# The macaron block in another static order: plan durations from the trace's pitch, leads in place of ranks

## The chip, the cores and the metric

The kernel runs on one core of one Trainium2 chip. The metric is the device time of one execution in microseconds (us), as the median of several runs; less is better. One profiled execution gives the trace. Times in the trace count from its first instruction.

## The reference

The input is 16 sequences of 512 tokens with 256 features in float32. The block is "macaron": half a feed-forward, attention, half a feed-forward, each on a layer norm without weights and each added to its input.

```
x = x + 0.5 * ffn(layernorm(x))
x = x + attn(layernorm(x))
x = x + 0.5 * ffn(layernorm(x))
```

The feed-forward is a mixture of 16 experts of width 128 and one shared expert of width 256. A router scores each token with a sigmoid, keeps 2 of 4 groups of experts by the sum of the two best scores in a group, and takes the 4 best experts of those. Each expert computes silu(x G) * (x U), then a down projection, and the four results are summed with normalised weights times 2.5.

The attention has 16 heads of 16 features. Q and K go through two linear layers with a gelu between and a softplus behind; V and a gate go through one layer and a gelu. There is no softmax: out = (q (k v) * scale + v) / (q sum(k) * scale + 256), times the gate, then a projection. So the product of k and v is a small matrix for each head.

## The kernel before, in words

**Pieces and engines.** The whole computation is cut into some seventy kinds of pieces; a piece runs on one engine and is named by kind and key: `("norm", r)` for routing r, `("proj", (n, i))` for sequence n. There are 32 routings: r = 0 to 15 are the first feed-forward of the sixteen sequences, r = 16 to 31 the second.

**Routing** of r: mean and variance (`stats`, VectorE), their root (`rootR`, GpSimd), `norm` (ScalarE), a split of the normed rows into a high and a low float16 part (`xs_hi` on ScalarE, `xs_lo` on VectorE), a transpose (`turnR`, TensorE), its eviction (`xtf_hi`, `xtf_lo`, ScalarE), `logits` (TensorE, lines L993 to L995), `sigmoid` (ScalarE), and on VectorE `scores`, `groups`, `experts`, `slots`, `weights`, with one small matmul piece, `rank`, between. Then GpSimd scatters the rows of each token to the regions of its four experts in a DRAM buffer `xd` (`scatter`, L1478, 16 indirect DMAs for a sequence).

**Stages and units.** The routings are grouped in six stages, of 4, 6 and 6 sequences in the first feed-forward and 5, 5 and 4 in the second. Once a stage's rows are scattered, a table of tiles is counted on VectorE (`count_big` to `table`), and its rows come back as pairs of tiles: `xload` (SP, a transposing DMA, L967) brings 512 rows, in two parts of 256 or in four of 128 ("quad"), each part with its own expert. TensorE works in units: a `gate` and an `up` of 512 columns (each row of three matmuls, high x high, high x low, low x high), between them `silu` (ScalarE, L1340) and then `prod` (VectorE, L1732), and two `down` pieces (L1140) into one PSUM bank, which `yev` (ScalarE, L1347) evicts and `ystore` (SP, L976 and L978) writes to DRAM. There are 144 pair units, two shared-expert units for each of the 32 routings (down on L1144), and 32 dense units: the last two routings, 30 and 31, are not scattered; each of the 16 experts runs over all their tokens (`dense_down`, L1155; `dense_sum`, L1754).

**Sums and attention.** When a stage's results are stored, GpSimd gathers them (`gather`, L1492) and VectorE adds them up (`combine`, L1771). Then the attention of the sequence runs, from `statsA` to `residual`, mostly on four "side" PSUM banks, and its result feeds routing 16 + n.

**Weights** are loaded by SP at the start (`wload`), transposed on TensorE (`turn_w`, L1005) and evicted (`w_hi`, `w_copy` on ScalarE, `w_lo` on VectorE).

**The order.** Class `Plan` writes the order of all pieces before the program is built. It is a list planner: it knows for each kind its engine and duration (`WEIGHT`), which pieces must come before, which buffers and banks are free when, a cost for ScalarE's change of function table (`SWITCH`) and a time on the shared DMA resource (`MOVES`). In `put_in_order` it looks at all open pieces, asks `could_begin` for the earliest moment of each (its engine is free, its inputs are there, a bank is free), and puts the smallest. `put` advances the engine's clock, and sets `landed`, the moment at which followers may begin. Each engine's program is then the sequence of its own pieces in that order (`walk`), with semaphore waits. At run time nothing is reordered: a piece that waits holds all that stand behind it on its engine. That goes for the DMA issues of SP and GpSimd too. Which kind of unit TensorE takes next (shared, pair, dense) is chosen in `unit_for`, by the earliest possible start.

Before, the choice in `put_in_order` is by time, with a rank for ties, and three kinds get half a microsecond:

```
first = at - (KEPT if p[0] in self.HELD_FOR else 0.0)
if best is None or (first, self.rank(p)) < best[:2]:
```

Of the kernel before, what the change touches and what calls it, by code (L numbers as in the profile page):

```python
# [7 lines left out]
ACT = mybir.ActivationFunctionType  # L8
# [7 lines left out]
SEQS, TOK, D = 16, 512, 256  # L16
# [31 lines left out]
RING_W = 8  # L48
RING_S = 3
RING_F = 1  # L50
OLDER, PER_SEQ = 0.9, 0.01
LATE, FILL, LAST, SUMS = 1.5, 1.2, 1.6, 1.4
OWN_XTF = 2 * SEQS - 1
RING_P = 3
RING_Y = 6
RING_H = 3
GATES, DOWNS, SIDES = 2, 1, 4
SWITCH = 1.3
KEPT = 0.5
# [54 lines left out]
class Plan:  # L114
# [2 lines left out]


    WEIGHT = dict(
        SP=dict(wload=0.5, load=0.5, store=0.5, zero_rows=1.0, xload=2.6, ystore=0.5),  # L120
        PE=dict(turn_w=0.5, small=0.4, turnR=0.95, logits=0.75, rank=0.25, turn_tab=0.3, gate=1.36, up=1.36, down=0.89, dense_down=0.89,
                turnA=0.95, proj=2.65, second=3.5, gproj=1.36, kv=1.85, z=0.5, apply=1.85, regroup=0.95, out=4.4),
        ACT=dict(small_hi=0.6, w_hi=0.6, w_copy=0.6, norm=2.1, normA=2.1, xs_hi=1.05, xtf_hi=1.03, xtf_lo=1.03, sigmoid=0.9,
                 silu=0.62, yev=0.62, xta_hi=1.2, gelu=2.0, absolute=1.05, exp=2.1, ln=2.1, gate_gelu=1.9, ot=1.6),
        POOL=dict(rootR=1.7, rootA=1.7, scatter=5.1, gather=5.1),
        DVE=dict(small_lo=0.6, w_lo=0.69, group_p=0.5, stats=1.85, xs_lo=1.25, scores=0.8, groups=1.85, experts=2.3,
                 slots=1.5, weights=2.2, count_big=3.0, pick_big=2.4, count_rest=3.2, table_cols=3.6, table=0.3, prod=0.7, shared_sum=0.7, combine=3.3,
                 statsA=1.85, xta_lo=1.4, add_bias=1.4, gate_bias=0.7, finish=1.25,
                 dense_weights=1.6, dense_sum=1.1, kv_mask=0.45, mix=3.0, gate_out=1.45, residual=1.4))
# [8 lines left out]
    ROUTING = ("stats", "norm", "xs_hi", "xs_lo", "turnR", "xtf_hi", "xtf_lo", "logits", "sigmoid", "scores", "groups",  # L138
               "experts", "rank", "slots", "scatter")
    HELD_FOR = ("silu", "prod", "down")  # L140
# [19 lines left out]
    def __init__(self, split, n_ffn):  # L160
        self.engine = {name: e for e, pieces in self.WEIGHT.items() for name in pieces}
        self.weight = {name: w for pieces in self.WEIGHT.values() for name, w in pieces.items()}
        self.free = dict.fromkeys(self.WEIGHT, 0.0)
        self.moved, self.table = 0.0, None
        self.steps, self.count, self.order, self.ended = [], Counter(), {}, {}
        self.begin, self.missing, self.followers, self.open = {}, {}, {}, []
        self.idle = [(b, None, 0, 0.0) for b in range(SIDES)]
        self.banks, self.y_free, self.h_freed_by = {}, {}, {}
        self.rooms = [(i, 0.0) for i in range(RING_X)]
        self.stays, self.stay_count = {}, [0] * RING_X  # L170
        self.halves = [(i, None, 0.0) for i in range(2)]
        self.half_of, self.half_count = {}, [0, 0]
        self.units, self.unit_of_pair, self.evicts = [], {}, []
        self.next_pair = self.next_shared = 0
        self.next_dense = 0, 0
        self.unit_now = {}
        self.stage = stages()
        self.pairs = sum(st["tiles"] for st in self.stage) // 2
        self.tables = unit_tables()
        assert len(self.tables) == self.pairs  # L180
        self.split, self.n_weights, self.n_ffn = split, len(split), n_ffn
        self.lay_out()
        self.put_in_order()
# [214 lines left out]
                best = start, ("dense", DENSE[d], e)  # L398
        return best

    def rank(self, p):

        name, key = p
        if name == "gate" or name == "up":
            unit = self.unit_now[key] if name == "gate" else self.units[key]
            return LATE if unit[0] == "shared" else FILL if unit[0] == "pair" else LAST
        n = key[0] if isinstance(key, tuple) else key
        if name in self.MIDDLE:
            return SUMS if n >= SEQS else OLDER + PER_SEQ * n
        if name in self.ROUTING and n >= SEQS:  # L410
            return OLDER + PER_SEQ * (n - SEQS)
        if name in self.EARLY and key < SEQS:
            return LATE
        return self.RANK.get(name, 1)
# [1455 lines left out]
```

How the kernel before makes its waits and increments, by code:

```python
        def side_is_free(pe, taker, key, b=0):  # L823
            _, freed, n, _ = plan.banks[taker, key][b]
            if freed is not None:
                pe.wait_ge(counts[freed], n)
# [11 lines left out]
        def stay_loaded(engine, stay):  # L838
            engine.wait_ge(xb_loaded[stay[0]], 16 * (stay[1] + 1))
# [1 line left out]
        def stay_stored(engine, stay):  # L841
            engine.wait_ge(xb_stored[stay[0]], 16 * (stay[1] + 1))
# [1 line left out]
        def combined(engine, c):  # L844
            if c in DENSE:
                for b in range(2):
                    engine.wait_ge(dense_done, 2 * (nth("dense_sum", (c, E - 1, b)) + 1))
                return
            engine.wait_ge(comb_done, 8 * (nth("combine", (c, 1)) + 1))
# [30 lines left out]
        def xtf_is_free(act, r):  # L880
            if r == OWN_XTF:
                act.wait_ge(gproj_done, 2 * SEQS)
            elif r >= RING_F:
                act.wait_ge(up_done, xtf_read(r - RING_F))
                act.wait_ge(logits_done, r - RING_F + 1)
# [20 lines left out]
            def wload(n):  # L906
                if n >= RING_W:
                    sp.wait_ge(w_turned, n - RING_W + 1)
                kind, i = groups[n]
                for (a, b), src in weight_dmas(kind, i):
                    dst = staging[n % RING_W][:, a:b]
# [6 lines left out]
            def load(key):  # L918
                slot, before = stay = plan.stays[key]
                kind, n = key
                if before:
                    sp.wait_ge(xb_stored[slot], 16 * before)
                if kind == "R1":
                    src = xview[n]
                else:
```

## Time and profile before

| | |
|---|---|
| device time, median of 3 runs | 1795.66 us (1788.85 to 1799.07) |
| span of the profiled execution | 1789.3 us (6.4 us under the median) |
| TensorE (PE) busy | 1644.5 us, 92%, 12493 matmuls |
| weight loads (PEld) busy | 1255.9 us, 70% |
| VectorE (DVE) busy | 1096.0 us, 61% |
| GpSimd (POOL) busy | 1044.1 us, 58% |
| ScalarE (ACT) busy | 911.5 us, 51% |
| mean granted TensorE clock | 0.979 |
| DMA | 343.39 MB, mean 192 GB/s |

Busy times are unions of the instructions of an engine. In a table by stage the columns are: from and to, length, then for each engine its busy time with the count of its instructions, in the order PE, PEld, DVE, ACT, POOL, then the granted clock of TensorE as a share of 2.4 GHz, the mean busy share of the 16 DMA engines and GB/s. In a list of waits a row reads: the engine, line and tensor that waited, the arrow to what ended the wait, the sum of the waits in us, how many there were, the longest. In a list by time a row reads: start and length in us, engine, line, operation, tensors, shape, count, and in brackets the engine's idle time before it and what ended that.

### The profile page before, as it was taken

How to read it: one execution, taken by the hardware profiler on the slowest of the kernel's cores; microseconds unless marked ns; L12 is line 12 of the kernel's file. 1: busy time of each engine (PE TensorE's matmuls, PEld its weight loads, DVE VectorE, ACT ScalarE, POOL GpSimd, SP SyncE). 2: the span in 40 equal slices, each digit the busy share in tenths (PEclk: the TensorE clock that was granted, in tenths of full speed). 3: DMA queues.
4: the chain of work that ended last, by engine and by line, in shares of the span. 5: the costliest groups of instructions: out<-in, count | busy, mean ns of one | idle time of the engine just before them, and what ended most of it. 6: DMA issues, size and time to landing. Idle time of an engine off the chain costs nothing.

```text
span 1789.3 us, 40015 instructions
## 1 busy us (share of the span) xinstructions
PE 1644.5 (92%) x12493; PEld 1255.9 (70%) x12493; DVE 1096.0 (61%) x3414; ACT 911.5 (51%) x1387; POOL 1044.1 (58%) x1186
## 2 busy tenths in 40 slices
PE   5767999989999998999999999999999999898998
PEld 3534767767777777777777777787787787676565
DVE  4875465665565656757645655755555776344787
ACT  6323434435675565675656656656566656332111
POOL 3477674677736557737346446355366676644673
PEclk9988999999999999999999999999999999999999
DMA  9637989899856776869467678588478799998552
GB/s 298 227 127 194 224 242 218 239 259 232 215 134 184 191 166 186 192 146 228 111 170 200 162 159 205 113 185 193 129 198 189 188 266 210 244 227 227 150 168 80
DMA packets 502897, 343.39 MB, mean 192 GB/s; under 512 B 333591, under 2 KB 471982, under 8 KB 502702
## 3 DMA queue, kind: packets, MB, share of 16 engines
q1 hardware_dynamic: 456434, 214.92, 49.6%
q0 software_dynamic: 46080, 125.89, 25.1%
q8 instruction: 117, 1.92, 0.5%
q14 instruction: 78, 0.64, 0.1%
q10 hardware_dynamic: 188, 0.03, 0.0%
HBM read 96.37 MB, written 168.82 MB: 148 GB/s over the span
## 4 chain that ended last, share of the span: by engine, by line
PE 47%; POOL 20%; issue 10%; DVE 8%; SPq 6%; DMA 6%; ACT 3%; DVEq 0%; POOLq 0%; ACTq 0%
POOL xd L1478 11%; PE bank L1140 8%; POOL yg L1492 7%; PE bank L993 6%; PE bank L995 5%; PE bank L994 5%; PE bank L1193 5%; SPq L967 4%; PE bank L1155 3%; DMA yg<-yd,idx 3%; PE bank L1144 2%; DVE xb L1771 2%; PE bank L1083 2%; PE bank L1084 2%; PE bank L1088 2%
## 5 line engine op out<-in xcount | busy, mean ns | idle before, releaser
L1478 POOL DMA_INDIRECT xd<-xs,idx x480 | 481.0, 1002 | 448.7 <-DVE idx L1629 165.9
L1492 POOL DMA_INDIRECT yg<-yd,idx x480 | 479.4, 999 | 211.5 <-issue 151.4
L993 PE MATMUL bank<-xtp,gu_hi 128*128 128x128 f16 (+1 forms) x1728 | 369.4, 240 | 26.3 <-DMA xtp<-xd 16.2
L994 PE MATMUL bank<-xtp,gu_hi 128*128 128x128 f16 (+1 forms) x1728 | 368.3, 239 | 0.0
L995 PE MATMUL bank<-xtp,gu_lo 128*128 128x128 f16 (+1 forms) x1728 | 367.0, 239 | 0.0
L1732 DVE SCALAR_TENSOR_TENSOR h<-bank,h 128x512 f32<-128x512 f32 x240 | 165.5, 689 | 277.2 <-PE bank L995 187.6
L1140 PE MATMUL bank<-dn,h 128*128 x1152 | 309.6, 392 | 19.7 <-ACT ybuf L1347 10.0
L1347 ACT ACTIVATE ybuf<-bank 128x512 f32<-128x512 f32 x288 | 171.4, 595 | 293.5 <-PE bank L1140 272.1
L1340 ACT ACTIVATE h<-bank 128x512 f32<-128x512 f32 x240 | 142.2, 597 | 303.7 <-PE bank L1088 161.4
L1140 PEld LDWEIGHTS bank<-dn,h 128*128 128x128 f32 x1152 | 203.7, 192 | 65.3 <-issue 39.7
L1771 DVE SCALAR_TENSOR_TENSOR xb<-yg,comb,xb 128x256 f32<-128x256 f32 x480 | 195.3, 477 | 79.1 <-DMA yg<-yd,idx 78.9
L993 PEld LDWEIGHTS bank<-xtp,gu_hi 128*128 x1728 | 170.1, 98 | 54.8 <-issue 35.2
L994 PEld LDWEIGHTS bank<-xtp,gu_hi 128*128 x1728 | 170.8, 99 | 26.3 <-issue 0.3
L995 PEld LDWEIGHTS bank<-xtp,gu_lo 128*128 x1728 | 170.4, 99 | 7.8
L1144 PE MATMUL bank<-dn,h 128*128 128x256 f32 x512 | 127.0, 391 | 28.4 <-DVE h L1732 15.6
L1083 PE MATMUL bank<-xtf,gu_hi 128*128 128x512 f16 x312 | 121.1, 388 | 13.1 <-ACT xtf L1321 7.0
L1144 PEld LDWEIGHTS bank<-dn,h 128*128 128x128 f32 x512 | 93.1, 191 | 48.5 <-DVE h L1732 23.3
L1084 PE MATMUL bank<-xtf,gu_hi 128*128 128x512 f16 x312 | 121.1, 388 | 0.0
L1193 PE MATMUL bank<-at,act 128*128 128x256 f32 x512 | 117.0, 382 | 0.0
L1193 PEld LDWEIGHTS bank<-at,act 128*128 128x128 f32 x512 | 95.5, 190 | 13.1 <-issue 0.2
L1088 PE MATMUL bank<-xtf,gu_lo 128*128 128x512 f16 x312 | 94.7, 386 | 0.2 <-issue 0.2
L1295 ACT ACTIVATE xn<-xb,shift,rstd 128x256 f32<-128x256 f32 x128 | 66.3, 590 | 45.2 <-POOL shift L1462 29.4
(240 smaller groups left out, 2791.2 us busy)
## 6 DMA issues: line engine op xcount, KB each, us to landing
yd<-ybuf SPq DMA_DIRECT2D x144, 256.0 KB
yd<-ybuf SPq DMA_DIRECT2D x288, 128.0 KB
xr<-xb SPq DMA_DIRECT2D x30, 512.0 KB, 3.9
xb<-xr SPq DMA_DIRECT2D x30, 512.0 KB, 5.3
xb<-in_attn_x_dram SPq DMA_DIRECT2D x16, 512.0 KB, 5.0
out_dram<-xb SPq DMA_DIRECT2D x16, 512.0 KB, 2.8
xd<-xs,idx POOLq DMA_INDIRECT x480
yg<-yd,idx POOLq DMA_INDIRECT x480
```

Of the source, the lines that this page charges most:

```text
L993: pe.matmul(out_ap, a_hi, b_hi, start=(i == 0), stop=False)
L994: pe.matmul(out_ap, a_hi, b_lo, start=False, stop=False)
L995: last = pe.matmul(out_ap, a_lo, b_hi, start=False, stop=(i == n - 1 and not more))
L1083: pe.matmul(ps[:], gu_hi[:, e, m, k], rows_t[:, 0, k], start=(k == 0), stop=False)
L1140: last = pe.matmul(dst, h[:, g % RING_H, c], w, start=True, stop=True)
L1144: last = pe.matmul(dst, h[:, (g - 1 + s) % RING_H, c], dn[:, E + s, :], start=(s == 0), stop=(s == SHARED - 1))
L1193: last = pe.matmul(dst, act32[:, i, k, t * P:(t + 1) * P], at2[:, (K2, Q2)[i], k], start=(k == 0), stop=(k == KT - 1))
L1347: act.activation(flat(ybuf[:, t % RING_Y]), down_ps[k % DOWNS][:], ACT.Copy).then_inc(yev_done, 1)
L1478: pool.indirect_dma_start(out=xd[buffer_of[q]][:, :], out_offset=bass.IndirectOffsetOnAxis(ap=idx[:, r % SEQS, t, k:k + 1], axis=0), in_=x ...
L1492: pool.indirect_dma_start(out=yg[:, half, t % 2, j].bitcast(U32), out_offset=None, in_=yd[buffer_of[q]][:, :], in_offset=bass.IndirectOffs ...
L1732: dve.scalar_tensor_tensor(out=h[:, g % RING_H], in0=up_ps[:], scalar=INV_W, in1=h[:, g % RING_H], op0=ALU.mult, op1=ALU.mult).then_inc(pr ...
L1771: dve.scalar_tensor_tensor(out=part, in0=yg[:, half, par, j], scalar=comb[:, c % SEQS, t, j:j + 1], in1=part, op0=ALU.mult, op1=ALU.add).t ...
```

## The change

Nothing is added to or removed from the program; the pieces are put in another order, and the buffers, banks and waits that follow from the order change with it. What changes in `Plan`:

- All durations in `WEIGHT` are replaced. Most fall by 2 to 10%, some by more (`gelu` 2.0 to 1.15, `gate_gelu` 1.9 to 1.05, `sigmoid` 0.9 to 0.2, `pick_big` 2.4 to 1.7, `table_cols` 3.6 to 2.6), a few rise (`small_hi` 0.6 to 1.5, `count_rest` 3.2 to 3.65, `xload` 2.6 to 2.75).
- The engines start at 2.6 us (SP) and 10 us (`STARTS`), not at 0.
- A follower may begin `AFTER` its predecessor's end by a figure for each engine, not by 0.25; seven kinds hand over `SOONER`; a DMA lands by kind (`LANDING`), not 2.0 us after its move.
- `rank`, `KEPT` and the constants behind them go. In their place every kind has a lead (`URGENT`), for classes: a0 and r0 are the sequences of the first stage, a1 and r1 the other sequences of the first feed-forward and of the attention, a2 and r2 the second feed-forward, r3 the two dense routings, d, p and s the units, x the rest. The piece with the smallest `at - urgency` is put next. A lead may put a piece ahead of one that could begin sooner, and its engine then stays free until it begins.

```diff
     WEIGHT = dict(
-        SP=dict(wload=0.5, load=0.5, store=0.5, zero_rows=1.0, xload=2.6, ystore=0.5),
-        PE=dict(turn_w=0.5, small=0.4, turnR=0.95, logits=0.75, rank=0.25, turn_tab=0.3, gate=1.36, up=1.36, down=0.89, dense_down=0.89,
-                turnA=0.95, proj=2.65, second=3.5, gproj=1.36, kv=1.85, z=0.5, apply=1.85, regroup=0.95, out=4.4),
...
+        SP=dict(wload=0.5, load=0.6, store=0.6, zero_rows=0.5, xload=2.75, ystore=0.57),
+        PE=dict(turn_w=0.44, small=0.4, turnR=0.89, logits=0.68, rank=0.14, turn_tab=0.22, gate=1.3, up=1.3, down=0.87, dense_down=0.87,
+                turnA=0.87, proj=2.6, second=3.47, gproj=1.31, kv=1.79, z=0.44, apply=1.79, regroup=0.88, out=4.34),
...
+    AFTER = dict(PE=0.2, ACT=0.16, DVE=0.12, POOL=0.15, SP=0.25)
+    LANDING = dict(wload=4.5, load=2.8, store=2.2, zero_rows=7.0, xload=3.0, ystore=2.2, scatter=2.4, gather=2.6)
+    STARTS = dict(SP=2.6, PE=10.0, ACT=10.0, DVE=10.3, POOL=10.0)
+    SOONER = dict(proj=0.6, second=0.6, apply=0.75, turnR=0.41, turnA=0.4, out=0.6, gelu=0.0)
...
-    RANK = dict(down=0, dense_down=0, silu=0, yev=0, prod=0, rootR=0, rootA=0)
...
-        self.free = dict.fromkeys(self.WEIGHT, 0.0)
+        self.free = dict(self.STARTS)
...
-    def rank(self, p):
+    URGENT = dict(
...
+        down=dict(dp=0.65, ds=0.65),
+        experts=dict(r0=0.66, r1=0, r2=-0.31, r3=0.86),
+        gate_out=dict(a0=-0.3, a1=2.73),
+        ln=dict(a0=0.1, a1=3.09),
+        load=dict(x=0.09),
+        prod=dict(d2=1.03, p2=0.65, s1=0.65, s2=0.85),
+        scatter=dict(r0=-1.44, r1=-0.56, r2=0.31),
+        sigmoid=dict(r0=-0.17, r1=1.74, r2=-0.01, r3=0.16),
+        silu=dict(d2=0.23, p2=0.7, s1=0.78, s2=0.5),
+        slots=dict(r0=2.28, r1=-0.32, r2=0.06),
+        store=dict(x=0.29),
+        turnR=dict(r0=0, r1=1.41, r2=0.06, r3=0.61),
+        turn_w=dict(x=-1.38),
+        w_copy=dict(x=1.16),
+        w_lo=dict(x=0.13),
+        xtf_hi=dict(r0=3.14, r1=0.53, r2=3.84, r3=2.28),
...
+        slope = self.URGENT["slope"].get(cls[0], 0.0)
+        return self.URGENT[name][cls] - slope * n
...
-                first = at - (KEPT if p[0] in self.HELD_FOR else 0.0)
-                if best is None or (first, self.rank(p)) < best[:2]:
-                    best = first, self.rank(p), p
+                first = at - self.urgency(p)
+                if best is None or first < best[0]:
+                    best = first, at, p
...
         if name == "xload" and self.is_quad(key) or name == "ystore" and self.is_quad(key // 2):
-            weight *= 2
+            weight *= 1.95
         if name in ("gate", "up"):
             unit = self.unit_now[key] if name == "gate" else self.units[key]
-            weight += 0.12 if unit[0] == "pair" and self.is_quad(unit[1]) else 0.0
+            weight += 0.06 if unit[0] == "pair" and self.is_quad(unit[1]) else 0.0
...
-        landed = end + 0.25
+        landed = end + self.AFTER[self.engine[name]] - self.SOONER.get(name, 0.0)
         if name in self.MOVES:
             self.moved = max(self.moved, at + 0.4) + self.MOVES[name]
-            landed = max(end, self.moved) + 2.0
+            landed = max(end, self.moved) + self.LANDING[name]
```

## Rows read from the trace of the kernel before

**Rows 1.** The page's first part: busy us, share of the span, instructions.

```profile
PE 1644.5 (92%) x12493; PEld 1255.9 (70%) x12493; DVE 1096.0 (61%) x3414; ACT 911.5 (51%) x1387; POOL 1044.1 (58%) x1186
```

**Rows 2.** Busy time by stage: PE, PEld, DVE, ACT, POOL, clock, DMA, GB/s.

```profile
10.00:61.00 51.00, 39.44 (x277) 28.91 (x278) 33.80 (x107) 37.16 (x66) 6.23 (x17) 0.93 1.03 332
61.00:90.00 29.00, 19.66 (x135) 12.74 (x133) 24.07 (x111) 7.25 (x13) 22.45 (x25) 0.88 0.54 182
90.00:134.00 44.00, 27.07 (x167) 15.23 (x168) 34.65 (x157) 11.26 (x18) 34.38 (x40) 0.81 0.36 125
134.00:178.00 44.00, 31.90 (x231) 20.57 (x229) 24.50 (x115) 14.46 (x23) 34.33 (x41) 0.81 0.74 196
178.00:402.00 224.00, 204.60 (x1820) 158.25 (x1821) 137.18 (x552) 92.10 (x154) 145.87 (x164) 0.99 0.92 236
402.00:1520.00 1118.00, 1074.19 (x8281) 846.38 (x8280) 680.39 (x1994) 688.91 (x1011) 650.67 (x721) 0.99 0.75 182
1520.00:1655.00 135.00, 119.50 (x1004) 94.26 (x1002) 56.50 (x147) 42.41 (x74) 66.58 (x71) 0.96 0.94 232
1655.00:1785.00 130.00, 128.19 (x591) 79.59 (x589) 104.22 (x237) 17.92 (x30) 76.14 (x78) 1.00 0.45 133
```

**Rows 3.** Two neighbouring matmuls of a shared gate, in order of time.

```profile
44.68 0.38 PE L1083 MATMUL bank<-xtf,gu_hi 128*128 128x512 f16 x1
44.90 0.38 PE L1084 MATMUL bank<-xtf,gu_hi 128*128 128x512 f16 x1
```

**Rows 4.** The chain of routing 0 to its first scatter, and the first pair, by time.

```profile
22.32 1.22 DVE L1559 TENSOR_TENSOR xs<-xn,xs 128x1024 f16<-128x1024 f32 x1
...
31.72 0.61 PE L1024 MATMUL bank<-ident,xs 128*128 128x128 f16 x8
...
35.57 1.09 ACT L1326 ACTIVATE xtf<-bank 128x1024 f16<-128x1024 f16 x1
...
36.63 1.97 PE L1005 MATMUL bank<-ident,kqx 128*128 128x128 f32 x8 [3.05 <-DMA kqx<-in_ffn_down_w_dram]
...
41.81 0.22 PE L993 MATMUL bank<-rt_hi,xtf 128*128 128x16 f16 x1
...
42.45 0.17 PE L995 MATMUL bank<-rt_hi,xtf 128*128 128x16 f16 x1
...
48.10 0.26 ACT L1332 ACTIVATE scores<-bank 128x64 f32<-128x64 f32 x1
...
55.48 0.21 DVE L1598 TENSOR_REDUCE grank<-beats_ge 128x16 f32<-128x64 f32 x1
...
61.45 1.21 POOL L1478 DMA_INDIRECT xd<-xs,idx  x1 [26.48 <-DVE idx L1629]
...
159.09 0.39 PE L993 MATMUL bank<-xtp,gu_hi 128*128 128x256 f16 x1 [2.64 <-DMA xtp<-xd]
```

**Rows 5.** PE's waits for the product on DVE, from 402 to 1520 us.

```profile
PE bank L1144 <- DVE h L1732: 5.7, 5, 2.9
...
PE bank L1140 <- DVE h L1732: 0.8, 1, 0.8
```

**Rows 6.** The transposing loads of pairs (ns min/median/max), and SP's waits, 1520 to 1655.

```profile
L967 SPq DMA_TRANSPOSE xtp<-xd x432: 1188/1216/4364, 152.6 to 1639.9; - x144
...
SPq L939 <- DVE xb L1771: 2.2, 1, 2.2
...
SPq L961 <- PE bank L995: 1.7, 2, 1.1
```

**Rows 7.** Pair gates (L993), dense downs (L1155), last gathered and last dense sum.

```profile
1520.00:1660.00 140.00, 48.51 (x233) 23.04 (x232) 0.96 0.93 230
...
1520.00:1660.00 140.00, 6.36 (x20) 4.06 (x20) 0.96 0.93 230
...
1766.39 3.25 DVE L1771 SCALAR_TENSOR_TENSOR xb<-yg,comb,xb 128x256 f32<-128x256 f32 x8
...
1783.91 1.74 DVE L1754 SCALAR_TENSOR_TENSOR xb<-bank,dense_comb,xb 128x256 f32<-128x256 f32 x4 [0.17 <-PE bank L1155]
```

More of the change, by code:

```diff
@@ L50 @@
 RING_F = 1
-OLDER, PER_SEQ = 0.9, 0.01
-LATE, FILL, LAST, SUMS = 1.5, 1.2, 1.6, 1.4
 OWN_XTF = 2 * SEQS - 1
@@ L58 @@
 SWITCH = 1.3
-KEPT = 0.5
 ROUTE_STEPS = 27
@@ L119 @@
     WEIGHT = dict(
-        SP=dict(wload=0.5, load=0.5, store=0.5, zero_rows=1.0, xload=2.6, ystore=0.5),
-        PE=dict(turn_w=0.5, small=0.4, turnR=0.95, logits=0.75, rank=0.25, turn_tab=0.3, gate=1.36, up=1.36, down=0.89, dense_down=0.89,
-                turnA=0.95, proj=2.65, second=3.5, gproj=1.36, kv=1.85, z=0.5, apply=1.85, regroup=0.95, out=4.4),
-        ACT=dict(small_hi=0.6, w_hi=0.6, w_copy=0.6, norm=2.1, normA=2.1, xs_hi=1.05, xtf_hi=1.03, xtf_lo=1.03, sigmoid=0.9,
-                 silu=0.62, yev=0.62, xta_hi=1.2, gelu=2.0, absolute=1.05, exp=2.1, ln=2.1, gate_gelu=1.9, ot=1.6),
@@ L125 @@
[L125 to L129, printed above, removed]
+        SP=dict(wload=0.5, load=0.6, store=0.6, zero_rows=0.5, xload=2.75, ystore=0.57),
@@ new lines @@
+        PE=dict(turn_w=0.44, small=0.4, turnR=0.89, logits=0.68, rank=0.14, turn_tab=0.22, gate=1.3, up=1.3, down=0.87, dense_down=0.87,
+                turnA=0.87, proj=2.6, second=3.47, gproj=1.31, kv=1.79, z=0.44, apply=1.79, regroup=0.88, out=4.34),
+        ACT=dict(small_hi=1.5, w_hi=0.49, w_copy=0.49, norm=2.0, normA=2.0, xs_hi=0.96, xtf_hi=0.92, xtf_lo=0.92, sigmoid=0.2,
+                 silu=0.5, yev=0.5, xta_hi=1.0, gelu=1.15, absolute=0.96, exp=1.92, ln=1.92, gate_gelu=1.05, ot=1.57),
@@ new lines @@
+        POOL=dict(rootR=1.8, rootA=1.8, scatter=5.08, gather=5.08),
+        DVE=dict(small_lo=0.6, w_lo=0.61, group_p=0.42, stats=1.85, xs_lo=1.14, scores=0.81, groups=1.85, experts=2.3,
+                 slots=1.38, weights=2.22, count_big=3.0, pick_big=1.7, count_rest=3.65, table_cols=2.6, table=0.24, prod=0.61, shared_sum=0.61,
+                 combine=3.18, statsA=1.85, xta_lo=1.21, add_bias=1.21, gate_bias=0.61, finish=1.14,
+                 dense_weights=1.4, dense_sum=0.8, kv_mask=0.34, mix=3.03, gate_out=1.48, residual=1.21))
@@ L137 @@
               "residual", "gproj", "gate_bias", "gate_gelu")
-    ROUTING = ("stats", "norm", "xs_hi", "xs_lo", "turnR", "xtf_hi", "xtf_lo", "logits", "sigmoid", "scores", "groups",
-               "experts", "rank", "slots", "scatter")
-    HELD_FOR = ("silu", "prod", "down")
     TAKES = dict(turnA=2, proj=2, second=2, gproj=1, kv=1, z=1, apply=2, regroup=2, out=2, turnR=2, logits=1,
@@ L403, in rank, with urgency @@
+    def urgency(self, p):
         name, key = p
-        if name == "gate" or name == "up":
+        n = key[0] if isinstance(key, tuple) and not isinstance(key[0], str) else key
+        if isinstance(n, tuple):
+            n = n[1] + SEQS * (n[0] == "C2")
+        if name in ("gate", "up", "silu", "prod"):
             unit = self.unit_now[key] if name == "gate" else self.units[key]
-            return LATE if unit[0] == "shared" else FILL if unit[0] == "pair" else LAST
-        n = key[0] if isinstance(key, tuple) else key
@@ L408, in rank @@
[L408 to L414, printed above, removed]
+            cls = unit[0][0] + ("1" if unit[0] == "shared" and unit[1] < SEQS else "2")
+            n = 0
+        elif name in ("down", "yev", "ystore", "xload", "dense_down", "dense_sum", "shared_sum"):
+            cls = "d"
+            if name == "down":
+                cls += self.units[key[0]][0][0]
+            n = 0
+        elif name in self.MIDDLE or name == "rootA":
+            cls = "a2" if n >= SEQS else "a0" if n < CHUNKS[0][0] else "a1"
+            n = n % SEQS
+        elif name in self.EARLY or name in ("rootR", "scatter"):
+            cls = "r0" if n < CHUNKS[0][0] else "r1" if n < SEQS else "r2" if n < DENSE[0] else "r3"
+            n = n % SEQS
+        else:
+            cls, n = "x", 0
@@ L451, in put_in_order @@
                 break
-            p = best[2]
+            _, at, p = best
+            if p[0] == "gate":
+                at = self.could_begin(p)
             self.open.remove(p)
-            self.put(p, self.could_begin(p))
+            self.put(p, at)
         self.span = max(self.free.values())
```

62 lines of the change are left out of this document (added).

## The prediction

> **What bounds the kernel now.** I read the page's first part, then the busy times by stage, then who waits for whom on PE, then three stretches in order of time. PE is busy 1644.5 of the profiled span of 1789.3 us, 92%; no engine beside it passes 61% (PEld is PE's own weight load) [rows 1]. So the kernel is bound by PE, and all that another order of the same instructions can win is PE time that is not work: 144.8 us by this count. It is very uneven [rows 2]. Before the constants are ready at 10.2 us PE has none. From 10 to 61 us it idles 51 - 39.44 = 11.6 us, then 9.3, 16.9 and 12.1 us up to 178 us, together 49.9. From 178 to 402 it idles 19.4, from 402 to 1520 (attention, beside tile pairs) 43.8, from 1520 to 1655 15.5, from 1655 to the end under 6. In the two stretches from 90 to 178 the granted clock is 0.81, so part of the busy time there is spent at the lower of the two levels, 1.2 GHz.
>
> A busy PE is not a PE at work all the time either. Two matmuls of 512 columns start 0.22 us apart and are each shown as 0.38 us long [rows 3]; whenever PE stops, some 0.16 us of drained pipeline counts as busy. The room is therefore above 144.8 us, and I count no more than the 144.8.
>
> **What the planner believed, and what the trace shows.** The order comes from a list planner. At each step it takes the piece that could begin first, by its own durations, and appends it to the queue of its engine. Every queue is then served strictly in that order, so a piece whose input is later than the plan thought holds everything behind it. The edit changes durations, landing times, starts and tie-breaking; no piece is added or removed, so the work on each engine is the same, and every term below is a wait that goes or comes.
>
> **Term 1, the first routing.** The first scatter starts at 61.45 us [rows 4]. Before it stands the chain of sequence 0, and most of that chain is waiting, in four places. xs_lo ends at 22.32 + 1.22 = 23.54, and its turn begins on PE at 31.72, 8.2 us later, with weight turns in front of it. xtf_lo ends at 35.57 + 1.09 = 36.66, and the logits begin at 41.81, 5.1 us later, behind weight turns, one of which waited 3.05 us for its DMA, and a shared gate. The logits end at 42.45 + 0.17 = 42.62, and the sigmoid starts at 48.10, 5.5 us later. From the sigmoid's end at 48.36 to the experts step at 55.48 are 7.1 us, of which the two steps between need 2.7 (0.8 + 1.85 in the planner's table): 4.4 us. In sum 23 of the 38 us between 23.54 and 61.45 are waits.
>
> The old plan let PE begin at 0, with a weight landed 2.0 us after the end of its move; the new one lets PE begin at 10 and lands a weight 4.5 us after. So fewer weight turns can "begin" before the turn of sequence 0 and get in front of it. turn_w has a lead of -1.38, which lets routing pieces up to 1.4 us later pass it. Experts (0.66) and slots (2.28) pass w_lo (0.13). Against that, sigmoid stands at -0.17 beside w_copy at 1.16. Bounds: 0 (the queues only swap which piece waits) to 23 us. I take 10, near the first wait of 8.2, which is the one that the starting offset speaks to directly.
>
> Its worth: from 61.45 the scatters of the first four sequences follow each other on POOL, and the first pair starts on PE at 159.09 [rows 4], 97.6 us later. All this moves with the first scatter. Its cover: weight turns that are put off fit into the 38.3 us that PE idles from 61 to 178 [rows 2], so 10 us earlier is 10 us saved; without that cover they return on PE at full length, 0.44 us each by the new table.
>
> **Term 2, 178 to 402.** PE idles 19.4 us [rows 2]; I take 6, by the same reasoning as term 4, with bounds -6 and 12.
>
> **Term 3, 402 to 1520.** Of the 43.8 us the waits for the product on DVE (L1732) are seven rows that sum to 20.7, of which the first and the last stand in [rows 5]: 5.7, 4.5, 1.4 and 0.7 from 402 to 960, and 4.9, 2.7 and 0.8 after it. There the product stood on DVE behind something else when `up` was done. The old rule let silu, prod and down pass pieces that could begin 0.5 us sooner; the new leads are 0.65 to 1.03 for prod and 0.65 for down, and all durations on DVE and ACT are the pitch. I take half of 20.7, 10 us, and 7 of the other 23.1, together 17. Bounds: 43.8 at best; at worst the loss worked out for the third rival.
>
> **Term 4, 1520 to 1655.** SP is the pacemaker here: it waits 2.2 + 2.1 + 1.7 = 6.0 us for others in 135 us in three rows, of which the first and the last stand in [rows 6]. One transposing load takes 1.216 us at the median, two per wide pair and four per pair of narrow tiles. The old plan costs SP, per pair on average, (2.6 + 5.2)/2 for the load and (1.0 + 2.0)/2 for the two stores, 5.4 us, and PE 2.72 + 0.12 + 1.78 = 4.62: a hole of 0.78 us. The new plan has (2.75 + 5.36)/2 + (1.14 + 2.22)/2 = 5.74 and 2.6 + 0.06 + 1.74 = 4.40: a hole of 1.34 us. The stretch to 1660 has 233 matmuls of L993 [rows 7]; a pair has 8 (wide) or 16 (narrow), so 19.4 pairs, and 19.4 x 0.56 = 10.9 us of hole that the old plan did not see. A hole that is seen is filled with a dense unit, of which only 20 of 256 down matmuls, so two and a half units of 32, run before 1660. What is pulled forward is missing from the end, where PE is busy 128.19 of 130 us [rows 2]. Cap: the last gathered sum ends at 1766.39 + 3.25 = 1769.64, the last dense sum at 1783.91 + 1.74 = 1785.65 [rows 7]; with the dense work gone that chain of gathers is late next, 16.0 us sooner. I take 11, bounds 0 and 16.
>
> The row says that SP waits for almost nothing in this stretch. The Trainium skill ("Perfetto Trace Analysis", section "What 'DMA-bound' means") says that a stretch whose issuing sequencer is solid DMA slices is bound by that sequencer, and that larger descriptors are the remedy; by it no order helps there, term 4 is nothing and the sum is 33 us.
>
> **Parts at nothing.** Queues of SP and POOL are reordered too: scatter has -1.44 in the first stage, store 0.29, load 0.09. POOL is busy 58% [rows 1], and a load or store that slips by under 0.5 us is hidden by the three pair buffers; if that cover is gone, PE waits for xtp by as much as the load slips. The new weights for gelu, gate_gelu and pick_big shorten pieces that only gate attention, which runs beside pairs.
>
> **Sum.** 10 + 6 + 17 + 11 = 44 us, so 1789.3 - 44 = 1745 for the span. The profiled execution lies 6.4 us under the median of the runs shown (1795.66), so 1752.
>
> **The rivals.** *SP paces every pair stretch.* Terms 2 and 4 are nothing: 27 us, 1769. For it: SP's 6.0 us of waits in rows 6. Against it: dense units need no SP, and nearly thirty of the 32 were left for the end. The rule of that page is this rival.
>
> *The waits re-form.* The landings are taken from a run in the old order; in a new one other transfers meet, and PE waits elsewhere for as long. About 1792. For it: no single wait of PE for prod in the middle passes 2.9 us [rows 5], so they are scattered rather than one pattern.
>
> *Held engines, the slower case.* A lead lets a piece whose input comes later be put ahead of one that is ready, and the in-order engine then stands still. ln has 3.09 (twelve sequences), gate_out 2.73 (twelve), xtf_hi 3.84 (fourteen). Held at full length these are 37.1 + 32.8 + 53.8 = 123.7 us on ACT and DVE, in front of silu, prod and the eviction of the only `down` bank. PE waited 20.7 us for prod in the middle before. From 44/123.7 = 36% of it reaching PE the change loses; at half, 62 - 44 = 18 us slower, 1814. Against it: ACT is busy 51% and DVE 61%, so most of the hold falls on idle time.
>
> *All waits at the start go.* 23 + 10 + 25 + 16 = 74, so 1722.
>
> **How the numbers follow.** Forecast 0.39 (own range 1730 to 1762), SP 0.15, waits re-form 0.18, held engines 0.17, the large gain 0.11. A measurement of this kernel tells about 0.5% from no change, 1787 to 1805. Faster: 0.39 + 0.15 + 0.11 and 0.04 of the re-formed waits, 0.69. Within: 0.13 of the re-formed and 0.01 of the held. Slower: 0.16 of the held and 0.01 of the re-formed, 0.17. The range runs from 1716, which leaves half of the large gain out below, to 1807, which leaves some 0.13 out above.
>
> **What would show it.** Right: first scatter near 51 us and first pair near 149; more than 20 of the 256 dense down matmuls before the last pair; PE's waits for prod in the middle near 10 us; 12493 matmuls as before. Wrong: the first scatter still at 61; DVE or ACT idle in front of gate_out, ln or xtf_hi growing while PE's waits for prod or for ybuf grow; new waits for xtp.

## The result, and the profile after

The changed kernel takes 1741.75 us (median of 4 runs, 1735.50 to 1742.97); the kernel before, beside it, 1796.73. The ratio is 0.9681 with an interval of 0.9647 to 0.9714, so the change is worth 57 us, 51 to 63. The forecast was 1752, with 1716 to 1807 as range. A span is 2.1 us shorter than the device time of its execution, and each trace is of one execution: that of the changed kernel lies 1 us over the median and that of the kernel before some 5 us under it, so the traces show 48 of the 57 us.

The page's first part of the changed kernel, and its busy times (PE, PEld, DVE, ACT, POOL, clock, DMA, GB/s) between six events of its own trace: first scatter, first pair gate, first matmul of attention's second projection (`second`), last `residual`, last pair gate, end.

```profile
PE 1638.7 (94%) x12493; PEld 1246.5 (72%) x12493; DVE 1099.0 (63%) x3414; ACT 886.6 (51%) x1369; POOL 1049.1 (60%) x1186
...
0.00:34.20 34.20, 14.80 (x105) 10.27 (x105) 15.00 (x68) 16.38 (x28) 10.61 (x42) 1.00 0.86 257
34.20:146.10 111.90, 79.68 (x527) 52.16 (x528) 84.58 (x342) 45.59 (x76) 85.27 (x100) 0.86 0.73 230
146.10:415.60 269.50, 259.61 (x2285) 199.49 (x2284) 177.00 (x711) 122.14 (x201) 188.97 (x212) 1.00 0.99 246
415.60:1500.00 1084.40, 1055.43 (x8177) 831.90 (x8177) 668.63 (x1928) 650.32 (x977) 627.49 (x693) 1.00 0.74 182
1500.00:1612.50 112.50, 105.41 (x854) 79.51 (x852) 54.56 (x144) 34.22 (x57) 58.99 (x63) 0.97 1.04 238
1612.50:1740.90 128.40, 123.80 (x554) 73.18 (x552) 99.20 (x224) 17.91 (x30) 77.74 (x79) 1.00 0.47 143
```

The same six stretches of the kernel before, whose events lie at other times:

```profile
0.00:61.40 61.40, 39.84 (x279) 29.08 (x280) 34.01 (x108) 37.16 (x66) 13.64 (x50) 0.94 0.92 298
61.40:159.10 97.70, 60.37 (x391) 36.02 (x389) 76.09 (x346) 27.20 (x43) 76.49 (x87) 0.82 0.46 149
159.10:429.20 270.10, 249.47 (x2159) 191.49 (x2160) 158.91 (x623) 113.21 (x187) 181.69 (x206) 0.98 0.94 237
429.20:1545.40 1116.20, 1070.63 (x8286) 845.50 (x8284) 677.55 (x1980) 682.45 (x1006) 644.71 (x713) 0.99 0.74 183
1545.40:1651.00 105.60, 92.05 (x779) 71.99 (x778) 42.10 (x118) 32.33 (x54) 48.31 (x53) 0.95 0.94 226
1651.00:1789.30 138.30, 132.19 (x610) 81.85 (x607) 107.29 (x243) 19.12 (x32) 79.22 (x81) 1.00 0.46 137
```

What to see: the 12493 matmuls are the same [rows 1]. The length of a stretch less PE's busy time is PE's idle time: before 21.6, 37.3, 20.6, 45.6, 13.6 and 6.1 us, after 19.4, 32.2, 9.9, 29.0, 7.1 and 4.6. The sum falls from 144.8 to 102.2, by 42.6 of the 48.4 us that the span loses; the other 5.8 are busy time, 1644.5 to 1638.7.

The waits in between. PE's from `second` to the last `residual`, changed kernel (who waited, for what, us in total, times, longest); L1822 is the product, L1831 the sum of the shared expert, L1437 the eviction of `down`:

```profile
...
PE bank L1234 <- DVE xb L1831: 5.8, 8, 2.0
PE bank L1230 <- DVE h L1822: 5.1, 10, 1.1
PE bank L1230 <- ACT ybuf L1437: 4.9, 13, 0.9
...
PE bank L1234 <- DVE h L1822: 0.9, 2, 0.5
```

The product makes PE wait 6.0 us here; in the same stretch of the kernel before the rows of L1732, the first of them shown here, are 8.4, 5.6, 5.3 and 1.4, together 20.7 [rows 5 cut this stretch in two].

```profile
PE bank L1144 <- DVE h L1732: 8.4, 7, 2.9
```

The wait for the sum of the shared expert grew: it is 6.6 us here (5.8 and 0.8), and 1.3 before. From the last `residual` to the last pair it is `xtp` that PE waits for, first the kernel before, then the changed one:

```profile
PE bank L993 <- DMA xtp<-xd: 11.2, 5, 3.5
...
PE bank L1083 <- DMA xtp<-xd: 3.6, 5, 2.0
```

The chain of routing 0, by time:

```profile
18.91 1.23 DVE L1649 TENSOR_TENSOR xs<-xn,xs 128x1024 f16<-128x1024 f32 x1 [0.18 <-ACT xs L1406]
...
20.23 1.87 PE L1114 MATMUL bank<-ident,xs 128*128 128x128 f16 x16 [0.27 <-DVE xs L1649]
...
22.20 1.02 ACT L1416 ACTIVATE xtf<-bank 128x1024 f16<-128x1024 f16 x1
...
23.32 0.17 PE L1083 MATMUL bank<-rt_hi,xtf 128*128 128x16 f16 x1 [0.37 <-issue]
...
24.12 0.22 ACT L1422 ACTIVATE scores<-bank 128x64 f32<-128x64 f32 x1 [0.40 <-PE bank L1085]
...
27.11 0.22 DVE L1688 TENSOR_REDUCE grank<-beats_ge 128x16 f32<-128x64 f32 x1
...
34.21 1.30 POOL L1568 DMA_INDIRECT xd<-xs,idx  x1 [9.02 <-DVE idx L1719]
...
146.10 0.27 PE L1083 MATMUL bank<-xtp,gu_hi 128*128 128x256 f16 x1
```

The four waits of [rows 4], 8.2, 5.1, 5.5 and 4.4 us, are gone: the turn follows xs_lo after 0.1 us, the logits follow xtf_lo after 0.1, the sigmoid follows the logits at once, and from the sigmoid's end (24.34) to the experts step are 2.8 us. The weight turns went behind. Busy times of their line alone (PE, PEld, clock, DMA, GB/s):

```profile
10.00:34.20 24.20, 6.41 (x32) 5.23 (x32) 1.00 0.98 304
...
61.40:90.00 28.60, 5.88 (x44) 4.77 (x44) 0.94 0.81 262
90.00:146.00 56.00, 10.02 (x56) 8.40 (x56) 0.79 0.82 250
```

Of 136 transposes 32 run before the first scatter and 100 after 61.4 us; in the kernel before all 136 were done by then.

### The profile page after: what moved, and what is told of

It reads as the page before. It is cut to its first block, busy times and chain, and to the rows that moved or that the text cites. A ratio compares the mean times of both kernels' runs of the same rounds, so it can differ in the third digit from the quotient of the medians.

```text
span 1740.9 us, 40007 instructions
## 1 busy us (share of the span) xinstructions
PE 1638.7 (94%) x12493; PEld 1246.5 (72%) x12493; DVE 1099.0 (63%) x3414; ACT 886.6 (51%) x1369; POOL 1049.1 (60%) x1186
## 4 chain that ended last, share of the span: by engine, by line
PE 73%; DVE 8%; SPq 5%; issue 5%; ACT 3%; POOL 3%; DMA 2%; DVEq 0%; ACTq 0%; POOLq 0%
PE bank L1230 13%; PE bank L1083 9%; PE bank L1085 8%; PE bank L1084 8%; PE bank L1283 6%; PE bank L1234 5%; SPq L1057 4%; PE bank L1173 4%; PE bank L1174 4%; PE bank L1178 4%; PE bank L1344 3%; PE bank L1245 3%; POOL xd L1568 2%; PE bank L1303 2%; PE bank L1319 2%
## 5 line engine op out<-in xcount | busy, mean ns | idle before, releaser
L1822 DVE SCALAR_TENSOR_TENSOR h<-bank,h 128x512 f32<-128x512 f32 x240 | 165.8, 691 | 237.5 <-PE bank L1085 124.3
L1437 ACT ACTIVATE ybuf<-bank 128x512 f32<-128x512 f32 x288 | 171.2, 594 | 276.4 <-PE bank L1230 274.7
L1455 ACT ACTIVATE act<-bank,bias_col 128x512 f32<-128x512 f32 x96 | 62.8, 685 | 36.1 <-PE bank L1085 35.8
```

The costliest lines, as they stand in the source:

```text
L1437: act.activation(flat(ybuf[:, t % RING_Y]), down_ps[k % DOWNS][:], ACT.Copy).then_inc(yev_done, 1)
```

## The experiments

The table holds the median time of each kernel, its ratio to the kernel before with its interval, PE's idle time in the six stretches (length less busy, each kernel cut at its own events) with the sum, and PE's waits for the product between `second` and the last `residual`.

```
kernel                 us       ratio  interval        idle by stretch                  sum   product
before                 1796.7                          21.6 37.3 20.6 45.6 13.6  6.1   144.8  20.7
changed                1741.8   0.968  0.965 to 0.971  19.4 32.2  9.9 29.0  7.1  4.6   102.2   6.0
e1_durations_only      1798.3   1.002  0.999 to 1.005  18.5 38.0 13.6 54.2 10.6 14.4   149.3  20.5
e2_leads_only          1843.7   1.025  1.022 to 1.029  20.7 32.8 27.1 86.7  7.4  5.1   179.9  18.6
e3_starts_only         1795.9   1.000  0.997 to 1.004  20.2 37.8 16.8 46.7 17.4  4.6   143.4  21.3
e10_turn_w_later       1856.1   1.034  1.030 to 1.038  16.4 30.9 27.3 97.5  8.7  4.7   185.4  38.4
h1_start               1792.5   0.996  0.994 to 0.998  20.2 37.1 20.6 47.3 14.9  5.9   146.0  23.6
h2_to_attention        1779.2   0.989  0.985 to 0.993  19.1 32.0 17.6 48.1 19.0  4.6   140.4  20.6
h3_to_last_residual    1752.4   0.974  0.971 to 0.977  19.4 32.2  9.8 35.2  9.8  4.7   111.1  14.2
e11_dense_last         1763.0   0.978  0.975 to 0.982  19.4 33.5  9.2 28.9 22.5  5.6   119.2   5.7
f3_prods_down          1772.4   0.986  0.983 to 0.988  19.2 34.7  8.4 40.7  8.7 15.1   126.7  21.0
f1_prods_up            1815.1   1.008  1.005 to 1.011  21.1 38.4 21.8 60.7 19.2  4.9   166.1  17.4
e5_no_long_leads       1744.4   0.972  0.969 to 0.975  20.0 33.0  9.7 32.0  7.0  5.4   107.2   9.1
b2_searched            1711.8   0.952  0.950 to 0.955  18.8 31.1  9.1 22.9  4.1  5.0    90.9   9.1
```

### The durations alone, the leads alone

e1 has all the new numbers of time and the old rule of choice; e2 has the new rule and the old numbers of time.

```diff
 e1, against the changed kernel
-                first = at - self.urgency(p)
-                if best is None or first < best[0]:
+                first = at - (KEPT if p[0] in self.HELD_FOR else 0.0)
+                if best is None or (first, self.rank(p)) < best[:2]:
 e2, against the changed kernel
-    AFTER = dict(PE=0.2, ACT=0.16, DVE=0.12, POOL=0.15, SP=0.25)
-    STARTS = dict(SP=2.6, PE=10.0, ACT=10.0, DVE=10.3, POOL=10.0)
+    AFTER = dict(PE=0.25, ACT=0.25, DVE=0.25, POOL=0.25, SP=0.25)
+    STARTS = dict(SP=0.0, PE=0.0, ACT=0.0, DVE=0.0, POOL=0.0)
...
```

> The changed kernel with the old rule (ranks, half a microsecond for silu, prod and down) and no leads, but all new durations, starts and landings. Theory D (the durations make the plan fit the chip): most of the 55 us stay, 1745 to 1760. Rival L (the leads do it): 1785 to 1800. On the first routing, the theory of the prediction (the starting offset takes the weight turns out of the way) expects the first scatter before 45 us; its rival (the lead of turn_w does) expects it near 60 us as before.

> The changed kernel with all leads, but the old durations, starts at 0 and landings of 2.0. Theory D: the leads were chosen for other durations and are worth nothing here, 1785 to 1810. Rival L: 1745 to 1760. First scatter: the offset theory expects it near 60 us, the lead theory before 45 us.

Measured: 1798.3 and 1843.7 us. The new durations alone win nothing, the leads alone lose 46 us, both together win 57. So e1 lies where its rival put it, and e2 in neither of its two ranges. The first scatter starts at 57.7 us in e1 and at 43.8 in e2: it is the leads that move it, and hardly the offset of the starts. e1 pulls 53 of the 256 dense down matmuls ahead of the last pair (16 in the kernel before, 40 in the changed one), but in its middle the product makes PE wait 20.5 us as before. The two halves don't add: these leads win only beside these durations.

### The first routing: starts or the lead of turn_w

```diff
 e3, against the kernel before
-        self.free = dict.fromkeys(self.WEIGHT, 0.0)
+        self.free = dict(SP=2.6, PE=10.0, ACT=10.0, DVE=10.3, POOL=10.0)
-            landed = max(end, self.moved) + 2.0
+            landed = max(end, self.moved) + (4.5 if name == "wload" else 2.0)
 e10, against the kernel before
-                first = at - (KEPT if p[0] in self.HELD_FOR else 0.0)
+                first = at - (KEPT if p[0] in self.HELD_FOR else -1.38 if p[0] == "turn_w" else 0.0)
```

> The kernel before with only the starts (2.6 and 10 us) and the landing of weights (4.5) of the change. The prediction's term 1 expects the first scatter near 51 us and about 10 us of gain, 1786. Rival (the lead of turn_w is what matters): first scatter still at 58 to 62 us, time within 1 per cent of 1796.

> The kernel before with one lead alone: turn_w put 1.38 us later than its time. Lead theory: first scatter before 48 us and first pair before 150 us. Offset theory: first scatter near 60 us. The whole time may go either way, since every later choice of the planner changes with it; if the early gain survives, 1780 or less.

In e3 the turn of routing 0 and the first scatter stand where they stood (31.72 and 61.45 in [rows 4]):

```profile
31.04 0.61 PE L1024 MATMUL bank<-ident,xs 128*128 128x128 f16 x8
...
60.10 1.21 POOL L1478 DMA_INDIRECT xd<-xs,idx  x1 [25.82 <-DVE idx L1629]
```

In e10 they come 8 and 15 us sooner:

```profile
23.60 1.86 PE L1024 MATMUL bank<-ident,xs 128*128 128x128 f16 x16 [1.36 <-DVE xs L1559]
...
46.30 1.21 POOL L1478 DMA_INDIRECT xd<-xs,idx  x1 [6.74 <-DVE picked L1634]
```

So the lead of the weight turns moves the first scatter, and the offset of the starts hardly does. The last 10 us to the 34.2 of the changed kernel need the new durations too: e2, with all the leads, gets to 43.8. But e10 as a whole is 61 us slower by the ratio (two executions). Its first pair gate comes at 142.9 us, 16.2 before that of [rows 4] and sooner than in the changed kernel, and then this gain is lost in the order that follows: the middle idles 97.5 us instead of 45.6, and the product alone makes PE wait 38.4. So an earlier start need not be a gain.

### Where along the run the gain lies

h1, h2 and h3 take the changed kernel's order up to one point and the order of the kernel before from there on, as one list; the points are the first pair gate, the first `statsA`, and the last `residual`.

```diff
-        plan = Plan(split, N_FFN)
+        plan = Plan(split, N_FFN, ORDER)
```

> One order written out: the changed order up to the first pair's gate, then all that is left in the order of the kernel before. By the stretches of the two traces (PE idle before the first pair 58.9 us before, 51.6 after) the start alone is worth 7 to 13 us: 1783 to 1790. Rival (a gain at the start is given back, since what follows was fitted to another start): 1795 or more.

> The changed order up to the first attention piece, then the order of the kernel before. Stretches theory: the two first terms, 7 to 13 us and 11 us (PE idle from the first pair to the first second-layer matmul 20.6 before, 9.9 after), so 1772 to 1780. Rival (given back): 1790 or more.

> The changed order up to the last residual, then the order of the kernel before. Stretches theory: all but the last term, so 8 to 14 us over the changed kernel, 1750 to 1756. Rival (the tail is where the gain is cashed): 1765 or more.

By the ratios, times 1796.7, the gain up to each point is 7, 20 and 47 us, and 57 with the tail; the steps are 7, 13, 27 and 10, each uncertain by some 5. h2 and h3 lie where the theory of the stretches put them; h1, at 1792.5, lies between its two ranges. By its profile h1 shows no gain (span 1792.3, idle 146.0, against a profile of the kernel before that is 5 us under its median); by the interval of its ratio it gains 3 to 11 us. Why it is not the full 13 us by which the first pair moved is seen at the cut: its first scatter is at 36.0 us, but the old order puts one more routing turn in front of the first pair, and PE stands for it.

```profile
156.51 1.05 PE L1140 MATMUL bank<-ident,xs 128*128 128x128 f16 x16 [3.29 <-issue]
157.83 0.39 PE L1109 MATMUL bank<-xtp,gu_hi 128*128 128x256 f16 x1 [0.27 <-issue]
```

### The tail: no dense unit before the last pair

```diff
-        if d < len(DENSE) and self.next_shared > DENSE[d] and ("dense_weights", DENSE[d]) in self.ended:
+        if d < len(DENSE) and p >= self.pairs and self.next_shared > DENSE[d] and ("dense_weights", DENSE[d]) in self.ended:
```

> The changed kernel with no dense unit before the last pair; the order is the same up to the first dense unit. Term 4 of the prediction (dense units fill holes that SP leaves): PE's waits for xtp grow by 5 dense units' worth, 40 of 256 matmuls, and the time by 8 to 20 us, 1750 to 1762. Rival (SP paces and the holes are cheap): 1742 to 1746.

Measured: 1763.0 us, 0.9784 against 0.9681, so the dense work in front of the last pair is worth 18.5 us by the ratios (22 by the spans): by the ratios inside the 8 to 20 us that term 4 expected, and far from the rival. From the last `residual` on, e11 (PE, PEld, DVE, ACT, POOL, clock, DMA, GB/s):

```profile
1499.40:1612.40 113.00, 90.47 (x758) 68.93 (x757) 43.08 (x120) 31.74 (x53) 59.58 (x64) 0.94 1.01 234
1612.40:1762.80 150.40, 144.76 (x650) 85.58 (x646) 111.45 (x249) 20.31 (x34) 76.50 (x77) 0.99 0.40 126
```

The pairs themselves keep their pace: the same 196 matmuls of one pair gate line (8 of them logits) take 113.0 us here and 112.5 in the changed kernel, whose SP waits there for others in only three rows:

```profile
SPq L1051 <- PE bank L1085: 1.6, 2, 1.3
SPq L1066 <- ACT ybuf L1437: 1.1, 1, 1.1
SPq L1029 <- DVE xb L1861: 0.3, 1, 0.3
```

96 matmuls fewer lie in the pair stretch, its idle time grows from 7.1 to 22.5, and the work comes back at the end, 150.4 us long instead of 128.4. So PE does not set the pace of the pairs, and what it does in the holes is free. Only part of the idle time shows as a wait for `xtp`, which the expectation named: that rises by 4.4 us, from 3.6 to 8.0, the wait for the product by 6.4 and that for the eviction of `down` by 3.5.

What does set the pace is not shown. SP waits little for others, but the 16 DMA engines are busy all through both stretches too (mean share 1.04 and 1.01), and SP's own issues stretch: in the changed kernel two transposing loads take 2.51 us at 1539.11 and 4.79 us at 1542.90. No run here separates SP's issuing from the engines behind it.

### The product: later in a fitted order, sooner in an unfitted one

f3 is the changed kernel's order with 66 pieces of DVE put in front of 63 products: those which stood right behind a product and by the plan could have begun at least 0.5 us before it. All other queues are the same. f1 is the order of the kernel before, with products moved up DVE's queue past pieces that by the plan begin up to 1.0 us sooner.

```diff
 f3, against the changed kernel
-        plan = Plan(split, N_FFN)
+        plan = Plan(split, N_FFN, ORDER)
 f1, against the kernel before
+AHEAD = 1.0
+        plan = Plan(split, N_FFN, prods_up(plan), plan.units)
```

> The changed kernel's order written out, with 66 pieces of the VectorE queue moved in front of 63 of the 240 products that they stood right behind: those that could begin half a microsecond or more before the product, which is where the old rule put them. The queues of the other four engines are the same, piece for piece. Term 3 of the prediction (the leads of prod take PE's waits for the product out of the middle): these waits come back, some 15 us of them, 1757 to 1772. Rival (the middle gains by the order on PE, and the product's place is minor): 1742 to 1749.

> The kernel before with its products moved up in the VectorE queue, past pieces that could begin less than 1.0 us before the product's inputs were there (90 places of that queue differ); the queues of the other engines are the same. Term 3 as the prediction puts it (a lead of 0.65 to 1.03 for prod halves PE's waits for it): 10 us less, 1784 to 1790. Rival (VectorE stands still for the product and all behind it is late): 1800 or more.

f3: 1772.4 us, 31 more than the changed kernel. PE's waits for the product in its middle:

```profile
PE bank L1256 <- DVE h L1848: 12.3, 18, 2.5
PE bank L1260 <- DVE h L1848: 7.9, 5, 3.4
...
PE bank L1109 <- DVE h L1848: 0.8, 1, 0.8
```

and in its last stretch, where the changed kernel has none:

```profile
PE bank L1271 <- DVE h L1848: 10.4, 10, 2.1
```

The middle's product waits rise by 15.0 us to 21.0, the end's by 10.4, together 25.4; the span rises by 25.5, from 1740.9 to 1766.4. In these two traces a wait of PE for the product is paid in full.

f1: 1815.1 us, 15 slower than before by the ratio (0.8%). The product waits do fall, 20.7 to 17.4, but what was overtaken is late instead. In its middle PE waits for the sum of the shared expert (L1771) and for a mask of the routing (L1643), and in its pair stretch for `xtp`:

```profile
PE bank L1174 <- DVE xb L1771: 10.8, 8, 1.6
...
PE bank L1074 <- DVE mask L1643: 5.5, 6, 1.4
...
PE bank L1023 <- DMA xtp<-xd: 14.4, 5, 5.6
```

With a second row of 1.9 us for the sum, the first two are 18.2 us, and 2.6 in the kernel before; the middle's idle time rises by 15.1. The wait for `xtp` is 11.2 us before. So the product's lead was not a part that could be had by itself in the old order.

### Other lead numbers

e5 takes out the three long leads that the rival of the held engines priced (`gate_out` a1, `ln` a1 and `xtf_hi` r2, all to 0.06) and finds the order anew. Other leads as long stay in the table, `groups` r3 with 4.35 and `norm` r1 with 3.24 among them. b2 has an order that was found by varying the numbers of the lead table, and keeping what came out shortest when the order was laid out again with slower scatters, gathers and loads; it is written out as a list.

```diff
 e5, against the changed kernel
-        gate_out=dict(a0=-0.3, a1=2.73),
-        ln=dict(a0=0.1, a1=3.09),
-        xtf_hi=dict(r0=3.14, r1=0.53, r2=3.84, r3=2.28),
+        gate_out=dict(a0=-0.3, a1=0.06),
+        ln=dict(a0=0.1, a1=0.06),
+        xtf_hi=dict(r0=3.14, r1=0.53, r2=0.06, r3=2.28),
 b2, against the changed kernel
-        plan = Plan(split, N_FFN)
+        plan = Plan(split, N_FFN, ORDER)
```

> The changed kernel with its three long leads taken out of the table: gate_out of the second layer 2.73 to 0.06 us, ln of the second layer 3.09 to 0.06, xtf_hi of the third routing 3.84 to 0.06; the order is then found anew by the same rules. Rival of the prediction (an instruction that holds its engine up to 3 us for its lead delays what stands behind it): taking the leads out wins, 1715 to 1735 us. Theory (leads are numbers fitted to one order, and any other set gives a worse one): 1750 to 1800 us, with TensorE's idle time in the middle stretch, 29.0 us in the changed kernel, up by most of the difference.

> The changed kernel with another static order, written out as a list; instructions, tiles and buffers are the same. The order comes from varying the numbers of the lead table many times and keeping what came out shortest when the same order is laid out once more with scatters, gathers and the transposing loads of activations taken 15 to 30% longer than the plan takes them. Theory (the gain of the change is that of an order in which leads fit the durations, and more such fitting gives more): median 1705 to 1735 us, so ratio to before 0.950 to 0.966, with TensorE's idle time before the last pair below the changed kernel's (32.2 + 9.9 + 29.0 + 7.1 us in its four stretches after the first scatter). Rival (the plan's numbers are already followed as far as the chip follows them; more fitting fits only the plan): 1740 to 1765 us, and the idle time stays or moves to other stretches.

e5: 1744.4 us, 0.9718 against 0.9681 with intervals that overlap: no difference that these runs can tell. Neither expectation holds: these three leads cost nothing that shows, and are not needed either. "Any other set of leads is worse" falls, and b2 settles that, inside the range of its theory: 1711.8 us, 30 less than the changed kernel and 84 less than the kernel before in the same runs (1796.1). Its page and its stretches from the first scatter to the last `residual`:

```profile
PE 1621.6 (95%) x12493; PEld 1246.7 (73%) x12493; DVE 1097.0 (64%) x3414; ACT 880.8 (51%) x1362; POOL 1057.0 (62%) x1186
...
33.40:139.30 105.90, 74.84 (x529) 48.76 (x530) 85.77 (x344) 45.91 (x78) 80.92 (x94) 0.92 0.78 251
139.30:406.70 267.40, 258.30 (x2280) 198.10 (x2279) 175.98 (x712) 120.79 (x201) 190.73 (x216) 1.00 1.01 249
406.70:1485.20 1078.50, 1055.60 (x8216) 838.38 (x8215) 669.34 (x1928) 646.68 (x970) 647.86 (x705) 0.99 0.75 187
```

Idle time falls by 11.3 us to 90.9, busy time by 17.1 for the same matmuls. Of that 5.0 lie before the first pair, where 631 matmuls take 89.5 us instead of 94.5 (632) at a clock of 0.92 instead of 0.86 from the first scatter on. Why the other 12 fell was not tried.

## Why the prediction was right, and where it was wrong

**Direction, bound and size.** That PE's waits are what can be won held for 42.6 of the 48.4 us of span; the other 5.8 are busy time, which the prediction took as fixed. By idle time the four terms came out at 7.3, 10.7, 16.6 and 8.0, against 10, 6, 17 and 11 forecast: that 42.6 lies so near the sum of 44 is in part luck, as the misses cancel. 1752 was 10 us high: the span came out at 1740.9 against 1745, and that span lies 0.9 us under the median, not the 6.4 that were carried over from the kernel before. Over half of the miss is that carry-over. (A reading that no term uses: from 1655 us to the end PE idled 6.1 us, not under 6.)

**Term 1, the first routing (forecast 10).** The cause was wrong. Starts and landings of the weights were named; e3 has both and leaves the first scatter at 60.1. The lead of turn_w, named beside them, moves it (e10, and e2 against e1). Also wrong was that all which follows moves with the first scatter. It went from 61.4 to 34.2, 27 us and more than the bound of 23; the first pair went from 159.1 to 146.1, 13 against the forecast 10. The last of the first four sequences' 64 scatters ended at 149.8 before and at 126.1 after, but then PE turned weights and a routing and ran shared gates before the pair. So 13 by the place of the first pair, 7.3 by PE's idle time before it (58.9 to 51.6), and by h1 about 7 without what follows. That this is near 10 is luck, as the cause named for it is not the one that acted.

**Term 2 (forecast 6).** Too small. From the first pair to `second` the idle time fell 10.7 us (20.6 to 9.9), and the step from h1 to h2 is 13. The reasoning of term 4 covers about half: PE's wait for `xtp` fell there from 5.1 to 0.2 us. The rest is the shared sum (6.5 to 3.5), the product (3.5 to 1.0) and the eviction of `down` (4.9 to 3.1). No run takes this term by itself.

**Term 3 (forecast 17).** By idle time it is 16.6 (45.6 to 29.0), but made up otherwise than said. The product's waits fell by 14.7, not by half of 20.7; the 7 us from all other waits were 1.9, as the wait for the shared sum grew by 5.3. The step from h2 to h3 is larger, 27 by the ratios: the table shows 12.9 us of idle time less in the middle, 7.8 in the stretch before it and 9.2 in the one after, so this step can't be read as the middle alone. That late products are paid in full is shown by f3; that moving the product up by itself wins in the old order is refuted by f1.

**Term 4, the tail (forecast 11).** That dense units fill holes of the pair stretch is shown by e11: idle time to the last pair rises by 15.4 without them. That SP makes the holes is not. The sum took 8 logits for pair gates: without them it is 18.8 pairs and 10.5 us. The change got 6.5 there and 1.5 after it, 8.0 by idle time, and 10 by the step from h3. 40 of 256 dense downs came before the last pair, over the 20 that the prediction asked for.

**Parts at nothing.** Held: no wait for xtp grew; in the whole execution it went from 16.2 to 5.7 us.

**The rivals.** *SP paces every pair stretch* is half answered: e11 shows that the pairs keep a pace that PE doesn't set, and that a better order wins there all the same; whether it is SP's pace stays open. The Trainium skill ("Perfetto Trace Analysis", section "What 'DMA-bound' means") calls a stretch with a solid issuing sequencer bound by it; the trace agrees in so far as the 196 matmuls take 113.0 and 112.5 us, but SP's issues fill only some 94 of the 112.5. What was drawn from it, that the time can't fall, did not come true. *The waits re-form* is what e1 shows for the durations alone (149.3 idle), and e2 for the leads alone (179.9); the change with both escaped it. *Held engines* did not decide here: e5 takes the three priced leads away and the time stays. Its sign is half there: ACT's idle time just before xtf_hi grew from 13.3 to 30.7 us and DVE's before gate_out from 3.8 to 10.7, with none before ln. That is 24.3 of the 123.7 us priced, and PE's waits for the product fell all the same. e2 and e10 are slower by 2.5 and 3.4%; that held engines are the cause there is not shown.

**Still open.** Which of the many leads make the order a good one. Single parts taken alone gave nothing or a loss (e1, e2, e3, e10, f1), so the gain can't be divided among them by these runs. Open too is what paces the pairs, SP or the DMA engines.

## What to carry to other kernels

In this static order the planner's numbers worked as a set: new durations without new priorities gave 0, priorities without these durations lost 2.5%, both won 3.2%, and a further search for priorities won 1.7% more. So time the whole order, and don't trust a part that looks right alone: the order that moved the first scatter up by 15 us lost 61 in the end. Where something other than TensorE sets the pace of a stretch, look for work that doesn't use it, and put that in the holes.

## What the runs showed of the hardware

The clock at the lower level could be read from single matmuls. Shared gates of 512 columns in the changed kernel, before the first pair:

```profile
133.86 1.86 PE L1114 MATMUL bank<-ident,xs 128*128 128x128 f16 x16 [4.19 <-issue]
...
138.26 0.58 PE L1173 MATMUL bank<-xtf,gu_hi 128*128 128x512 f16 x1 [1.68 <-issue]
...
139.07 0.63 PE L1173 MATMUL bank<-xtf,gu_hi 128*128 128x512 f16 x1
139.50 0.63 PE L1174 MATMUL bank<-xtf,gu_hi 128*128 128x512 f16 x1
...
143.51 0.38 PE L1173 MATMUL bank<-xtf,gu_hi 128*128 128x512 f16 x1
143.72 0.38 PE L1174 MATMUL bank<-xtf,gu_hi 128*128 128x512 f16 x1
```

After two waits of 4.19 and 1.68 us the matmuls start 0.43 us apart, at 1.2 GHz; after PE has worked on without a gap they start 0.21 us apart, at 2.4 GHz. The Trainium skill ("TensorE: Matmul & The Clock Gate", section "Wait — 56ns, not 53.3ns?") gives 426.7 and 215.7 ns for these two, and the trace agrees. The granted clock was 0.50 from 133.9 to 141.0 us and 1.00 from 143.5 to 146.0. It was low ahead of these two waits too (0.55 from 126.0 to 129.7), so they are not shown to be what lowered it. What the rows do show is that the same matmul takes twice the time at the lower level, and that the stretch from the first scatter to the first pair has most of it: its clock was 0.82 before, 0.86 in the changed kernel and 0.92 in b2, against 0.98 to 1.00 in the two stretches behind it. PE's busy time for the same 12493 matmuls is 1621.6 us in b2, 1638.7 in the changed kernel, 1644.5 before and 1672.3 in e10: it isn't a constant to which only the waits are added.
